# Layer 3's experts: up product with the weights held and the rows streaming, expert numbers read four at a time

### Which function is being tuned?

```python
logits = einsum('btd,dn->btn', x, Wg); probs = softmax(logits)
top1_val, top1_idx = probs.max(-1), probs.argmax(-1)
masked = where(top1_idx == expert, top1_val, -inf)
vals, idx = top_k(masked, cap)                       # which tokens an expert keeps
h   = gelu(einsum('ncd,ndh->nch', x[idx], W1) + b1)  # 256 -> 512
out = einsum('nch,nhd->ncd', h, W2) + b2             # 512 -> 256
y[idx] = out                                         # dropped tokens keep x
```

### Which lines change?

The up weights of a tile's expert are first copied by VectorE from the ring into one of two fixed places (`up_own`), 1,028 columns with the bias. TensorE then holds a 128 x 128 block of weights and streams the 128 turned rows, so that the hidden values come out with features on partitions. ScalarE applies GELU to four blocks of 128 columns, takes the bias as its per-partition operand and writes `hT`, the held operand of the down product. `turn_hidden`, the copy `turned_hidden` and `add_b1` are gone; down(j) comes one turn earlier; expert numbers are read four at a time; an expert's block in the ring shrinks from 2,816 to 2,308 columns; and `try_bit` has one VectorE operation less. VectorE now waits for the weights, two tiles ahead, where TensorE waited before.

```diff
-                            e = expert_of(pe, j)
-                            place = bass.ds(e % RING, 1)
-                            pe.wait_ge(w_in[0], (e // 2 + 1) * 16)
-                            pe.wait_ge(w_in[1], ((e + 1) // 2) * 16 + 1)
                             pe.wait_ge(rows_c, j + 1)
+                            pe.wait_ge(filled, j + 1)
                             if j >= 2:
-                                pe.wait_ge(biased, j - 1)
-                            for k in range(KD):
-                                last = pe.matmul(psum[:, j % 2, :], rT[:, j % 2, k * P:(k + 1) * P],
-                                                 wring[:, place, k * FU:(k + 1) * FU].rearrange("p s n -> p (s n)"),
-                                                 start=(k == 0), stop=(k == KD - 1))
+                                pe.wait_ge(raw, j - 1)
+                            for f in range(NF):
+                                for k in range(KD):
+                                    lo = k * FU + f * P
+                                    last = pe.matmul(psum[:, j % 2, f * P:(f + 1) * P], up_own[:, j % 2, lo:lo + P],
+                                                     rT[:, j % 2, k * P:(k + 1) * P], start=(k == 0), stop=(k == KD - 1))
                             last.then_inc(up, 1)
...
                         for j in range(tiles):
                             up_product(j)
-                            if j >= 1:
-                                turn_hidden(j - 1)
                             if j + 1 < tiles:
                                 turn_rows(j + 1)
+                            if j + 1 == len(named) and j + 1 < tiles:
+                                named += experts_from(pe, j + 1)
                             if 1 <= j <= TOP_BIT + 1:
                                 sum_tally(j - 1)
...
-                            if j >= 2:
-                                down_product(j - 2)
+                            if j >= 1:
+                                down_product(j - 1, named[j - 1])
...
+                            act.wait_ge(up, j + 1)
+                            if j >= 2:
+                                act.wait_ge(down, j - 1)
+                            for f in range(NF):
+                                last = act.activation(hT[:, j % 2, f * P:(f + 1) * P], psum[:, j % 2, f * P:(f + 1) * P],
+                                                      ACT.Gelu_apprx_tanh,
+                                                      bias=up_own[:, j % 2, KD * FU + f:KD * FU + f + 1])
+                            last.then_inc(raw, 1)
...
+                        def fill(j, e):
+                            dve.wait_ge(w_in[0], (e // 2 + 1) * 16)
+                            dve.wait_ge(w_in[1], ((e + 1) // 2) * 16 + 1)
                             if j >= 2:
-                                dve.wait_ge(hid_t, j - 1)
...
+                                dve.wait_ge(raw, j - 1)
+                            dve.tensor_copy(up_own[:, j % 2, :], in_ring(e, 0, UP)).then_inc(filled, 1)
...
                         for j in range(tiles):
-                            if j + 1 < tiles:
-                                add_b1(j + 1)
-                            turned_hidden(j)
-                            if j <= TOP_BIT:
-                                try_bit(j + 1)
+                            if j + 2 == len(named) and j + 2 < tiles:
+                                named += experts_from(dve, j + 2)
+                            if j + 2 < tiles:
+                                fill(j + 2, named[j + 2])
+                            if 1 <= j <= TOP_BIT + 1:
+                                try_bit(j)
...
                             if j >= 1:
-                                add_b2(j - 1)
-                            if j > TOP_BIT + 3:
-                                add_dropped((j - TOP_BIT - 4) * 6, (j - TOP_BIT - 3) * 6)
+                                add_b2(j - 1, named[j - 1])
+                            if j > TOP_BIT + 4:
+                                add_dropped((j - TOP_BIT - 5) * 6, (j - TOP_BIT - 4) * 6)
```

More of the change, by code:

```diff
@@ L2808, in half_ffn3 @@
             E, NF, RING, tiles = E3, 4, 4, SLOT_TILES3
-            W = KD * FU + NF * D
-            AHEAD = 10
+            UP, DOWN = KD * FU + NF, NF * D
+            AHEAD, NAMED = 10, 4
             y = as_tokens(fc)
@@ L2815, in half_ffn3 @@
                 rows = big[:, ACC:ACC + tiles * D].rearrange("p (j d) -> p j d", d=D)
-                wring = sb("e3_wring", [P, RING, W + FU + D], on=own)
+                wring = sb("e3_wring", [P, RING, UP + DOWN + D], on=own)
+                up_own = sb("e3_up_own", [P, 2, UP], on=own)
                 rT = sb("e3_rT", [P, 2, KD * P], on=own)
-                h = sb("e3_h", [P, 2, FU], on=own)
                 hT = sb("e3_hT", [P, 2, FU], on=own)
@@ L2829, in half_ffn3 @@
                 got = [sem(f"e3_got{c}") for c in range(NCH)]
-                rows_t, rows_c, up, biased, raw, hid_t, hid_c, down, outc, stored, order, tallied, summed = (
-                    sem("e3_" + n) for n in ("rows_t", "rows_c", "up", "biased", "raw", "hid_t", "hid_c", "down", "outc",
+                rows_t, rows_c, filled, up, raw, down, outc, stored, order, tallied, summed = (
+                    sem("e3_" + n) for n in ("rows_t", "rows_c", "filled", "up", "raw", "down", "outc",
                                              "stored", "order", "tallied", "summed"))
@@ L2840, in _ @@
                             sp.dma_start(chunk_of(by_token, c), ctok[:, c * TPC:(c + 1) * TPC, :]).then_inc(written, 16)
+                        sp.sem_inc(w_in[1], 1)
                         for e in range(RING):
@@ L2876, in _, with experts_from, in_ring @@
                                 in_=rows[:, j, :], in_offset=None).then_inc(stored, 16)
-                    def expert_of(engine, j):
-                        return engine.value_load(places.tile_expert[0:1, j:j + 1], min_val=0, max_val=E - 1)
+                    def experts_from(eng, j):
+                        _, found = nc.values_load_multi_w_load_instructions(
+                            places.tile_expert[0:1, j:min(j + NAMED, tiles)], engines=[eng.engine], min_val=0, max_val=E - 1)
+                        return list(found)
+                    def in_ring(e, lo, n):
+                        return wring[:, bass.ds(e % RING, 1), lo:lo + n].rearrange("p s n -> p (s n)")
                     @block.tensor
@@ L2891, in up_product, with down_product @@
                         def up_product(j):
-                            e = expert_of(pe, j)
-                            place = bass.ds(e % RING, 1)
-                            pe.wait_ge(w_in[0], (e // 2 + 1) * 16)
-                            pe.wait_ge(w_in[1], ((e + 1) // 2) * 16 + 1)
                             pe.wait_ge(rows_c, j + 1)
+                            pe.wait_ge(filled, j + 1)
                             if j >= 2:
-                                pe.wait_ge(biased, j - 1)
-                            for k in range(KD):
-                                last = pe.matmul(psum[:, j % 2, :], rT[:, j % 2, k * P:(k + 1) * P],
-                                                 wring[:, place, k * FU:(k + 1) * FU].rearrange("p s n -> p (s n)"),
-                                                 start=(k == 0), stop=(k == KD - 1))
+                                pe.wait_ge(raw, j - 1)
[4 more added lines that the diff above has]
+                                                     rT[:, j % 2, k * P:(k + 1) * P], start=(k == 0), stop=(k == KD - 1))
                             last.then_inc(up, 1)
-                        def turn_hidden(j):
+                        def down_product(j, e):
                             pe.wait_ge(raw, j + 1)
-                            if j >= 2:
[L2908 to L2916, removed]
                             if j >= 2:
@@ L2919, in down_product @@
                             for f in range(NF):
-                                lo = KD * FU + f * D
                                 last = pe.matmul(psum[:, 2 + j % 2, 0:D], hT[:, j % 2, f * P:(f + 1) * P],
-                                                 wring[:, place, lo:lo + D].rearrange("p s n -> p (s n)"),
-                                                 start=(f == 0), stop=(f == NF - 1))
+                                                 in_ring(e, UP + f * D, D), start=(f == 0), stop=(f == NF - 1))
                             last.then_inc(down, 1)
@@ L2942, in _ @@
                         places.pe_trace(pe)
-                        pe.sem_inc(w_in[1], 1)
+                        named = experts_from(pe, 0)
                         turn_rows(0)
@@ L2954, in _ @@
                                 sum_surely()
-                            if j >= 2:
-                                down_product(j - 2)
-                        turn_hidden(tiles - 1)
-                        down_product(tiles - 2)
```

(53 more changed lines are left out.)

### What does the profiler show before the change?

One profiled execution on the slowest core, in us unless ns is written; L12 is line 12 of the kernel. 1 busy time (PEld: TensorE's weight loads), 2 busy tenths in 40 slices (PEclk: granted clock), 3 DMA queues, 4 the chain that ended last, 5 costly groups with the idle time before them and its releaser, 6 DMA issues. The chain is left out here.

```text
span 1656.9 us, 25980 instructions
## 1 busy us (share of the span) xinstructions
PE 1460.6 (88%) x8350; PEld 1109.5 (67%) x8350; DVE 983.8 (59%) x1754; ACT 658.6 (40%) x977; POOL 428.1 (26%) x366
## 2 busy tenths in 40 slices
PE   7987878765989999898999999999989899759894
PEld 5752333533777787687888888887877777636563
DVE  5666767335644364735777777776656333547665
ACT  3367767213233333324655555554332233211110
POOL 0602222000534400010333443332004434123331
PEclk9999999855999999899999999999998999869997
DMA  5348981642222240240220322210403322365643
GB/s 180 108 183 320 344 331 54 237 150 103 93 99 92 91 156 14 76 178 4 99 102 26 111 94 105 103 26 17 140 30 120 105 87 93 121 224 185 236 144 121
DMA packets 82919, 211.39 MB, mean 128 GB/s; under 512 B 10785, under 2 KB 57762, under 8 KB 74594
## 3 DMA queue, kind: packets, MB, share of 16 engines
q1 hardware_dynamic: 66944, 166.40, 28.1%
q0 software_dynamic: 15840, 43.27, 7.7%
q10 hardware_dynamic: 2, 0.00, 0.0%
HBM read 165.21 MB, written 44.43 MB: 127 GB/s over the span
## 5 line engine op out<-in xcount | busy, mean ns | idle before, releaser
L657 POOL DMA_INDIRECT results<-sb_big,sb_s_out_row x63 | 133.7, 2122 | 464.5 <-ACT sb_big L888 296.3
L962 DVE TENSOR_TENSOR sb_h_split<-sb_big,sb_h_split 128x2048 fp32r<-128x2048 f32 x78 | 178.5, 2289 | 87.0 <-ACT sb_h_split L957 87.0
L957 ACT CAST sb_h_split<-sb_big 128x2048 fp32r x78 | 146.7, 1903 | 33.7 <-issue 32.3
L853 PE MATMUL ps<-sb_big,sb_e_hT 128*128 x624 | 141.0, 379 | 1.1 <-DVE sb_e_hT L1010 1.1
L320 PE MATMUL ps<-sb_h_split 128*128 128x512 f32 x312 | 133.2, 427 | 3.8 <-issue 2.8
L1102 ACT COPY sb_g_space<-sb_big 128x1024 f32 x120 | 118.6, 1045 | 41.7 <-DMA sb_big<-in_l_routed 26.5
L1102 DVE COPY sb_g_space<-sb_big 128x1024 f32 x168 | 108.5, 699 | 41.7 <-DMA sb_big<-in_l_routed 19.2
L853 PEld LDWEIGHTS ps<-sb_big,sb_e_hT 128*128 128x128 f32 x624 | 118.2, 190 | 18.5 <-issue 1.3
L1505 POOL DMA_INDIRECT sorted_in<-sb_big,sb_p_slots x64 | 70.7, 1105 | 215.7 <-DVE sb_p_slots L1330 162.9
L322 PE MATMUL ps<-sb_h_split 128*128 128x512 f32 x312 | 123.8, 397 | 0.0
L321 PE MATMUL ps<-sb_h_split 128*128 128x512 f32 x312 | 123.7, 396 | 0.0
(11 more groups left out here) (450 smaller groups left out, 3171.2 us busy)
## 6 DMA issues: line engine op xcount, KB each, us to landing
sb_big<-in_l_routed SPq DMA_DIRECT2D x32, 1024.0 KB
sb_big<-in_l2f_routed SPq DMA_DIRECT2D x8, 3072.0 KB, 11.1
sb_e_wring<-in_l_experts SPq DMA_DIRECT2D x16, 1408.0 KB
sb_big<-in_l_routed SPq DMA_DIRECT2D x32, 512.0 KB
sb_big<-results SPq DMA_DIRECT2D x32, 512.0 KB, 7.5
sb_big<-sorted_in SPq DMA_DIRECT2D x18, 512.0 KB
by_token<-sb_big SPq DMA_DIRECT2D x12, 512.0 KB, 3.6
sorted_in<-sb_l1p_zero SPq DMA_DIRECT2D x2, 2048.0 KB, 9.6
```

The costliest lines, as they stand in the source:

```text
L657: pool.indirect_dma_start(out=results, out_offset=bass.IndirectOffsetOnAxis(ap=places.out_row[:, j:j + 1], axis=0), in_=self.tile(j), in_o ...
L853: last = pe.matmul(psum[:, 7, 0:D], self.hT[:, f // TPC, f % TPC * P:(f % TPC + 1) * P], self.weight(place, 2 * KD * self.F + f * D, D), s ...
L957: act.copy(self.own[part][:, 0, :], self.raw(e, part)).then_inc(self.own_high[part], 1)
L962: dve.tensor_tensor(self.own[part][:, 1, :], self.raw(e, part), self.own[part][:, 0, :], ALU.subtract).then_inc(self.own_low[part], 1)
```

### What were the times without the change?

| what | value |
|---|---|
| time, median of 3 | 1651.31 us (1649.03 to 1651.37) |
| the profiled execution's own time | 1658.65 us |
| its span in the profile | 1656.9 us |
| TensorE busy | 1460.6 us (88%) |
| VectorE busy | 983.8 us (59%) |
| ScalarE busy | 658.6 us (40%) |
| granted TensorE clock, mean | 0.936 |
| first to last up product of the changed stage | starts at 1480.6 and 1625.65 us |
| end of the span | 1656.9 us |

### What was predicted before the run?

The prediction took TensorE to bound the stage of 31 tiles. It summed 20 us from the turns and 4 us at the end, less 2 us for waits, to 22 us saved: 1629 us, range 1621 to 1637 us.

### Faster or slower?

Run time went down by 1.2%.

| | before | after |
|---|---|---|
| time, median | 1650.17 us (1647.37 to 1651.37, 4 runs) | 1628.62 us (1623.97 to 1631.71, 4 runs) |
| ratio, 95% interval | | 0.9878 (0.9852 to 0.9904) |
| profiled execution: its own time, its span | 1658.65, 1656.9 us | 1623.97, 1622.2 us |
| stage: first up product's start | 1480.6 us | 1462.8 us |
| last up product's start | 1625.65 us | 1596.52 us |

The kernel became 21.5 us faster; by the interval of the ratio, 16 to 24 us. The two spans differ by 34.7 us, and 17.8 us of that lie ahead of the stage, where both programs do the same but for VectorE's first two copies of weights: the profiled execution of before was 8 us over its kernel's median, and in the seven other traces of this document the stage began at 1462.8 to 1468.5 us.

A forecast was written before the change was run, and what follows sets the result against it.

The forecast's parts named there:

- Sixteen weight loads keep up with 128 columns each: TensorE's up product: 16 instructions of 128 columns, each with its own weight load, estimated at 0.108 us each, 1.73 us for 16.
- strongest way to a slower kernel: Up product: weight loads don't hide, 0.19 us each; up 3.0 us, turn 5.3 us, end near 1665 us; any slowdown over 0.2%: 0.04.
- A turn of 4.0 to 4.1 us, 20 us saved over 30 turns: TensorE's tile loop: a turn falls from 4.73 us to 4.0 to 4.1 us, saving 0.65 x 30 = 20 us.
- It stays under the turn: VectorE in the tile loop: loses two operations of 0.69 us, gains a copy of about 0.7 us, and stays under the turn.
- nothing counted for its earlier wait for weights: VectorE waits for weights two tiles earlier; with 18% fewer bytes the worst wait, 10.02 us, shrinks about as the lead does.
- The turn of the hidden values: 0.67 us of TensorE less 0.25 us that stay: TensorE's turn: turning hidden values and the gap behind leave, 0.67 us, of which about 0.25 us, turning the next rows, stays.
- Fixed addresses and rarer reads, 0.3 us a turn: TensorE's turn: with fixed addresses and rarer reads of expert numbers, up product plus gaps come 0.3 us lower.
- The end, 4 us: From last up product's start to last scatter's transfer: 12.9 us falls to about 9 us, with down one turn earlier.
- The sum: Whole kernel: 24 us saved, less 2 us for TensorE waiting for VectorE's search or a late load, makes 22 us.

### Why was the prediction right, and which of its terms were not?

The forecast was 1629 us, 1621 to 1637, faster; measured were 1628.6 us, against 1650.2 us before. The side was right, and so was the main cause: TensorE bounded the stage of the 31 tiles before, and the change took work from its turn. From one up product's start to the next it was 4.73 us, and it is 3.86 us where nothing else holds TensorE up: 0.44 us of turning the hidden values is gone, the gap of 0.25 us ahead of the up product has closed, and the up product takes 1.78 instead of 1.98 us. But only 0.38 us of these 0.87 arrived in the mean turn, because VectorE's order and late weights took the rest; a further 5.6 us were won at the end of the stage. In the traces the stage (first up product's start to the last scatter) is 16.9 us shorter, where 22 were forecast.

Both parts of the change are needed. The kernel before with only the expert numbers read four at a time took 1638.5 us against 1646.7 us (stage 5.9 us shorter); the changed kernel with the reads put back to one for each use took 1637.0 us against 1646.1 us (stage 8.9 us shorter, more than half of it at the end).

Point by point:

- **Sixteen weight loads keep up with 128 columns each.** Forecast 1.73 us for the up product's 16 instructions; measured 1.78 us, 0.111 us each. Right. The forecast came from another product's loads at half clock, 0.216 us each, halved; its strongest way to a slower kernel, 0.19 us for each of the 16, didn't happen. The Trainium skill, "TensorE: Matmul & The Clock Gate", section "LDWEIGHTS (loading the stationary operand)", gives P/1.2 ns for P columns, from which 107 ns for 128 columns is an estimate. The trace is in line with that, but doesn't single the load out: streaming alone, at the pace of the four instructions of 512 columns in 1.72 us, would take 0.107 us for 128 columns too.
- **A turn of 4.0 to 4.1 us, 20 us saved over 30 turns.** Mis-sized, twice. TensorE's own turn is shorter than forecast, 3.86 us. But the mean turn was 4.46 us after, against 4.83 us before, which is 11.3 us in all, a little more than half of the 20.
- **"It stays under the turn", of VectorE, and nothing counted for its earlier wait for weights.** This is the step that failed. VectorE's busy time in the stage did fall, from 104.0 to 76.9 us, but its order is not free: the copy of weights for two tiles ahead stood first in its turn, waited 31.4 us in sum for GELU and 19.5 us for weights, and held back the search step (TensorE waited 7.6 us for its counts) and the down bias, which starts the next load of weights. With only that copy moved to the end of VectorE's turn the kernel took 1610.7 us against 1646.7 us before, and the stage 125.3 us, 15.7 us under the changed kernel, with a turn of 3.84 us. Late weights were a part and not the root: with the later loads cut to 64 columns and the copy left in its place the stage still took 134.1 us.
- **The turn of the hidden values: 0.67 us of TensorE less 0.25 us that stay, so 0.42 us a turn.** Too much. Left out alone, beside the rarer reads, it shortened a turn by 0.28 us over the last ten turns, while the up product lengthened: 1.72 us in six of these ten turns with the turning, 1.96 to 1.98 us in eight of them without it.
- **Fixed addresses and rarer reads, 0.3 us a turn.** Too little. The rarer reads by themselves took 0.24 us off a turn over the last ten turns (44.4 us instead of 46.8), and the up product of the new form is another 0.2 us shorter than that of the old form without the turn of the hidden values.
- **The end, 4 us.** From the last up product's start to the last scatter 12.9 us passed before and 7.3 us after: 5.6 us. Right in kind, a little small. Before, two blocks of six updates of dropped tokens (2.4 us each) stood ahead of the last down bias on VectorE; after, one.
- **The sum.** In the stage 11.3 + 5.6 = 16.9 us against 22 forecast. That the total came so close is in part luck, of two kinds. TensorE's turn came out shorter than forecast, and that made up for a part of what VectorE's order cost. And the four runs of the kernel before that the table compares with lie about 4 us above the medians of its 29 later runs, 1646.7 and 1646.1 us; against those the gain is 17.4 to 18.0 us.

### What carries over to other kernels?

When an engine takes over a wait from another, look at what stands behind that wait in its own order, and not only at its busy time: the same copy, two tiles ahead of need, cost 15.7 us more at the head of VectorE's turn than at its end, where it stood nowhere on the chain of waits between the tiles. In this ring what frees a place had to be issued ahead of what waits for a loaded one. A value read into a register for each use is a real term where an engine is the bound: count it per turn.

### What did the runs show of the hardware?

- Reading an expert number from memory into a register took TensorE's sequencer 0.47 us (a load of 0.30, a register operation of 0.15, a check of 0.02), and VectorE's 0.52 us. In the kernel before each engine made two such reads a turn. Read four at a time, once in four turns on each engine, and nothing else changed, a turn fell from 4.68 to 4.44 us over the last ten turns. Reads don't count as busy; they show as gaps put down to issue (0.17 to 0.68 us ahead of a down product in the changed kernel with single reads).
- A float32 product of 128 columns with a weight load of its own ran at 0.111 us an instruction at full granted clock, in a stream of 16: 1.78 us, hardly more than the 1.72 us of 4 instructions of 512 columns. The Trainium skill, "TensorE: Matmul & The Clock Gate", section "Back-to-back issue gap", states a sustained 81 ns for 128 columns; these float32 instructions are slower than that, and here the measurement decides.
- GELU in four pieces of 128 columns out of the accumulator, each with its own bias, took 1.15 us, against 0.63 us for one of 512 columns from ordinary memory. In the changed kernel it stands on the chain ahead of the weight copy.
